# Second relation table kept as high and low float32r parts, gathered and multiplied as 512 columns

## What was changed

The second table's row grows from 256 to 512 numbers: a float32r high part and the remainder as a low part. ScalarE writes the high part from PSUM, VectorE subtracts it from PSUM for the low part (`rows_low`, four instructions for a block, placed behind the one-hots of a later block), and the store (`send`) goes out in four pieces of a block, from a buffer that now holds one block (both parts) where it held two. Layer 2 gathers 2 KB rows into a ring of 8 groups where it had 16, and multiplies the one-hot, now float32r, with 512 float32r columns in one product for each tile, where it had a float32 product over 256 columns. VectorE adds the two halves of the sum with one instruction more for each block. Layer 1's gather and aggregation stay as they were.

```diff
-RG = 16
+RG = (16, 8)
+REUSED = NG - min(RG)
...
-        self.table = [dram(f"table{l}", (NP * R, D), F32) for l in range(2)]
+        self.table = [dram(f"table{l}", (NP * R, (1 + l) * D), F32) for l in range(2)]
...
-        self.width = D + 1 if l == 0 else D
-        self.ring = s.sb("ring", [P, RG, TPG, ROW])
+        self.rg = RG[l]
+        self.row = D if l == 0 else 2 * D
+        self.width = D + 1 if l == 0 else 2 * D
+        self.ring = s.sb("ring", [P, self.rg, TPG, ROW if l == 0 else 2 * D])
         self.col = s.sb("col", [P, P])
-        self.oh = s.sb("oh", [P, HALF, TPG // HALF, P])
+        self.oh = s.sb("oh", [P, HALF, TPG // HALF, P], F32 if l == 0 else F32R)
+        self.tiles = self.ring if l == 0 else self.ring[:, :, :, :].bitcast(F32R)
...
-                eng.indirect_dma_start(self.ring[:, q % RG, t, 0:D], None, self.g.table[self.l][:, :],
+                eng.indirect_dma_start(self.ring[:, q % rg, t, 0:self.row], None, self.g.table[self.l][:, :],
                                        bass.IndirectOffsetOnAxis(ap=self.g.idx[:, at:at + 1], axis=0)
-                                       ).then_inc(self.landed[q % RG], 16)
+                                       ).then_inc(self.landed[q % rg], 16)
...
-                                          self.ring[:, ds(q & (RG - 1), 1), t, 0:self.width].rearrange("p o n -> p (o n)"),
+                                          self.tiles[:, ds(q & (self.rg - 1), 1), t, 0:self.width].rearrange("p o n -> p (o n)"),
...
+    EARLY = 0
...
-        rows = wr
+        rows = wr[:, :, :].rearrange("p a (n r i d) -> p (a n) r i d", n=NC // 2, r=R // NC, i=2)
...
+            def rows_low(lo, hi):
+                for n in range(lo, hi):
+                    reach(eng, hi_ok)
+                    V.tensor_tensor(rows[:, n, :, 1, :].bitcast(F32R), pm[:, n, 0:CW].rearrange("p (r d) -> p r d", d=D),
+                                    rows[:, n, :, 0, :], ALU.subtract).then_inc(lo_ok, 1)
+
             def step(b, k, prev):
                 agg.onehots(eng, b, seq)
+                if b > 1:
+                    rows_low(EARLY, NC)
                 if prev:
                     low_part(1 - k)
                     keys(1 - k)
@@ -688,6 +703,8 @@
                 front(k)
                 if b == NB - 1:
                     low_part(k)
+                if prev:
+                    rows_low(0, EARLY if b < NB - 1 else NC)
...
-                    eng.wait_ge(rows_ok, b)
+                    eng.wait_ge(lo_ok, NC * b)
...
-            def store(b, k):
-                reach(eng, stored[k], 16)
+            def store(b):
                 for n in range(NC):
+                    reach(eng, stored[n], 16)
                     reach(eng, chunk_ok)
-                    ins = nc.scalar.copy(rows[:, k, n * CW:(n + 1) * CW], pm[:, n, 0:CW])
-                    if b == NB - 1 and n == NC // 2 - 1:
-                        ins.then_inc(half_ok, 1)
-                        reach(eng, half_ok)
-                        eng.dma_start(table_rows(g, 1, b)[:, 0:R * D // 2], rows[:, k, 0:R * D // 2]).then_inc(stored[k], 16)
-                ins.then_inc(rows_ok, 1)
-                reach(eng, rows_ok)
-                lo = R * D // 2 if b == NB - 1 else 0
-                eng.dma_start(table_rows(g, 1, b)[:, lo:], rows[:, k, lo:]).then_inc(stored[k], 16)
+                    nc.scalar.copy(rows[:, n, :, 0, :].bitcast(F32R),
+                                   pm[:, n, 0:CW].rearrange("p (r d) -> p r d", d=D)).then_inc(hi_ok, 1)
+
+            def send(b, lo, hi):
+                for n in range(lo, hi):
+                    reach(eng, lo_ok)
+                    eng.dma_start(table_rows(g, 1, b)[:, n * 2 * CW:(n + 1) * 2 * CW],
+                                  rows[:, n, :, :, :].rearrange("p r i d -> p (r i d)")).then_inc(stored[n], 16)
...
+                if b > 1:
+                    send(b - 2, EARLY, NC)
                 if prev:
-                    store(b - 1, 1 - k)
+                    store(b - 1)
...
+                    send(b - 1, 0, EARLY if b < NB - 1 else NC)
...
-            store(NB - 1, (NB - 1) % 2)
+            store(NB - 1)
+            send(NB - 1, 0, NC)
+            for n in range(NC):
+                reach(eng, stored[n], 16)
...
+        xl = s.sb("xl", [P, D])
...
-                    ins = V.tensor_tensor(xb[:, j, :], xb[:, j, :], bo[:, :], ALU.add)
+                    V.scalar_tensor_tensor(out=xb[:, j, :], in0=agg.pagg[:, j, 0:D], scalar=g.dinv[:, ds(n - 1, 1)],
+                                           in1=xb[:, j, :], op0=ALU.mult, op1=ALU.add)
+                    ins = V.scalar_tensor_tensor(out=xl[:, :], in0=agg.pagg[:, j, D:2 * D], scalar=g.dinv[:, ds(n - 1, 1)],
+                                                 in1=bo[:, :], op0=ALU.mult, op1=ALU.add)
...
-                    ins = V.scalar_tensor_tensor(out=xb[:, j, :], in0=agg.pagg[:, j, 0:D], scalar=g.dinv[:, ds(n - 1, 1)],
-                                                 in1=xb[:, j, :], op0=ALU.mult, op1=ALU.add)
+                    eng.sem_inc(agg.agg_free, 1)
+                    ins = V.tensor_tensor(xb[:, j, :], xb[:, j, :], xl[:, :], ALU.add)
...
-                    eng.sem_inc(agg.agg_free, 1)
```

More of the change, by code:

```diff
@@ L86, in __init__ @@
         self.bound = s.sb("bound", [1, P], I32)
-        self.reuse = s.sb("reuse", [1, NG - RG], I32)
+        self.reuse = s.sb("reuse", [1, REUSED], I32)
         self.iota = s.sb("iota", [P, P])
@@ L162, in startup @@
         bni = s.sb("bni", [P, NB + 1], I32)
-        uio = s.sb("uio", [1, NG - RG], I32)
-        ush = s.sb("ush", [1, NG - RG], I32)
+        uio = s.sb("uio", [1, REUSED], I32)
+        ush = s.sb("ush", [1, REUSED], I32)
         idi = s.sb("idi", [P, P], I32)
@@ L262, in _ @@
             eng.iota(b128i[:, :], [[1, 1]], base=0, channel_multiplier=P).then_inc(io, 1)
-            eng.iota(uio[:, :], [[1, NG - RG]], base=2, channel_multiplier=0).then_inc(io, 1)
+            eng.iota(uio[:, :], [[1, REUSED]], base=2, channel_multiplier=0).then_inc(io, 1)
             eng.iota(g.nodei[:, :], [[P, NB]], base=0, channel_multiplier=1).then_inc(io, 1)
@@ L322, in edges @@
                 V.tensor_copy(bi[:, :], bf[:, :]).then_inc(bi_ok, 1)
-                seq(V.tensor_scalar(ush[:, :], dl[0:1, TPG - 1:(NG - RG) * TPG:TPG], 7, None, ALU.logical_shift_right))
+                seq(V.tensor_scalar(ush[:, :], dl[0:1, TPG - 1:REUSED * TPG:TPG], 7, None, ALU.logical_shift_right))
                 seq(V.tensor_tensor(g.reuse[:, :], ush[:, :], uio[:, :], ALU.add))
@@ L497, in __init__ @@
         self.groups_in, self.gate, self.ring_ok = sems["groups_in"], sems["gate"], sems["ring_ok"]
-        self.landed = [s.sem(f"landed{j}") for j in range(RG)]
+        self.landed = [s.sem(f"landed{j}") for j in range(self.rg)]
         self.agg_ok, self.agg_free = sems["agg_ok"], sems["agg_free"]
@@ L508, in count @@
     def count(self, eng, between=None):
+        rg = self.rg
         for q in range(NG):
-            eng.wait_ge(self.landed[q % RG], 16 * sum(min(TPG, NT - p * TPG) for p in range(q % RG, q + 1, RG)))
+            eng.wait_ge(self.landed[q % rg], 16 * sum(min(TPG, NT - p * TPG) for p in range(q % rg, q + 1, rg)))
             eng.sem_inc(self.groups_in, 1)
@@ L516, in gather @@
     def gather(self, eng):
+        rg = self.rg
         for q in range(NG):
-            if q >= RG and q % FREE == 0:
-                last = eng.value_load(self.g.reuse[0:1, q + FREE - 1 - RG:q + FREE - RG], min_val=2, max_val=NG + NB)
+            if q >= rg and q % FREE == 0:
+                last = eng.value_load(self.g.reuse[0:1, q + FREE - 1 - rg:q + FREE - rg], min_val=2, max_val=NG + NB)
                 eng.wait_ge(self.pairs, last)
@@ L533, in begin @@
         if self.l == 0:
-            for j in range(RG):
+            for j in range(self.rg):
                 ins = self.nc.vector.memset(self.ring[:, j, :, D:ROW], 1.0)
@@ L611, in gnn_first @@
         xn_ok, xT_ps, high_ok, low_ok, split_ok = (s.sem(n) for n in ("xn_ok", "xT_ps", "high_ok", "low_ok", "split_ok"))
-        chunk_ok, half_ok, rows_ok = (s.sem(n) for n in ("chunk_ok", "half_ok", "rows_ok"))
+        chunk_ok, hi_ok, lo_ok = (s.sem(n) for n in ("chunk_ok", "hi_ok", "lo_ok"))
         p_ok, p_free, kt_ok, er_ok, kf_ok, kv_done = (s.sem(n) for n in (
@@ L616, in gnn_first @@
         kept = [s.sem(f"kept{k}") for k in range(2)]
-        stored = [s.sem(f"stored{k}") for k in range(2)]
+        stored = [s.sem(f"stored{n}") for n in range(NC)]
         dve_own = g.dve_own
@@ L710, in _ @@
             keys((NB - 1) % 2)
+            rows_low(0, NC)
             agg.end(eng)
@@ L834, in step @@
                 nc.scalar.activation(kr[:, k, :], kt[:, k, :], ACT.Relu).then_inc(er_ok, 1)
+                if prev:
+                    send(b - 1, 0, EARLY if b < NB - 1 else NC)
+            for n in range(NC):
+                eng.sem_inc(stored[n], 16)
             for k in range(2):
```

(7 more changed lines are left out.)

## The computation

```python
xn = layernorm(x)                          # 6250 nodes x 256
for l in range(2):                         # 8 relations, 100000 edges, dst sorted
    W = einsum('rb,bio->rio', coeffs[l], bases[l])
    h = einsum('ni,rio->rno', x_l, W)      # the "table": 8 rows of 256 for each node
    msg = h[edge_type, src] * deg_inv[dst][:, None]
    agg = segment_sum(msg, dst, 6250)
    x_l = agg + x_l @ self_loops[l]        # relu after the first layer
x = x + x_l + linear_attention(xn)
x = x + expert_ffn(layernorm(x))           # top-1 of 32 experts
```

## Baseline

| what | value |
|---|---|
| measured time | 3384.87 us median of 3 (3381.06 to 3385.8) |
| the profiled execution | 3376.37 us, span 3374.5 us |
| PE / PEld / DVE / ACT / POOL busy, share of span | 71% / 52% / 32% / 19% / 49% |
| startup, 0 to 337 us | granted PE clock 0.99, DMA share 0.67, 226 GB/s |
| inside layer 1, 1000 to 1300 us | PE busy 234.94 us, clock 0.86, DMA share 0.39, 127 GB/s |
| inside layer 2, 2300 to 2600 us | PE busy 192.53 us, clock 0.77, DMA share 0.30, 89 GB/s |

### Profiler output for the unedited kernel

The page is one execution under the profiler, slowest core; times in us unless marked ns, Lnnn a source line. Parts: engine busy times, 40 slices in busy tenths (PEclk is TensorE's granted clock), DMA queues, the critical chain, the costliest instruction groups (busy, mean ns, idle before and its releaser), DMA issues. The chain is left out here.

```text
span 3374.5 us, 38868 instructions
## 1 busy us (share of the span) xinstructions
PE 2401.8 (71%) x9732; PEld 1742.8 (52%) x9732; DVE 1069.0 (32%) x3122; ACT 625.1 (19%) x1391; POOL 1642.5 (49%) x1712
## 2 busy tenths in 40 slices
PE   7999357777777777778792666666666666677287
PEld 4788235555555555555561444444445444455165
DVE  3787022222222222222230233333333333334133
ACT  4455101111111111111120011111111112110033
POOL 0000555555555555555507555555555555551544
PEclk9999668888888888888895777777777777778587
DMA  8764433333333333333323233332233332331531
GB/s 228 245 238 195 139 99 128 125 127 128 126 126 126 126 126 125 125 125 126 126 84 112 82 90 89 91 90 87 87 89 91 91 90 87 89 88 32 173 106 53
DMA packets 159893, 397.30 MB, mean 118 GB/s; under 512 B 34926, under 2 KB 92241, under 8 KB 145932
## 3 DMA queue, kind: packets, MB, share of 16 engines
q0 software_dynamic: 81648, 219.65, 21.9%
q10 hardware_dynamic: 35772, 124.12, 9.5%
q1 hardware_dynamic: 42337, 51.93, 5.4%
HBM read 260.70 MB, written 138.94 MB: 118 GB/s over the span
## 5 line engine op out<-in xcount | busy, mean ns | idle before, releaser
L524 POOL DMA_INDIRECT gnn_ring<-table,g_idx x1564 | 1507.2, 964 | 1391.4 <-PE gnn_pagg L567 664.6
L567 PE MATMUL gnn_pagg<-gnn_ring,gnn_oh 128*128 x3904 | 1212.0, 459 | 460.6 <-issue 406.1
L567 PEld LDWEIGHTS gnn_pagg<-gnn_ring,gnn_oh 128*128 128x128 f32 x3904 | 836.9, 228 | 865.6 <-issue 739.6
L551 DVE TENSOR_TENSOR gnn_oh<-gnn_col,g_dst 128x256 f32<-128x256 f32 x976 | 409.3, 425 | 1438.1 <-DVEq L50 1201.1
L809 ACT COPY second_wr<-gnn_pm 128x512 f32<-128x512 f32 x196 | 102.2, 598 | 1094.6 <-DMA pre_rows<-wrel 1029.0
L1089 ACT ACTIVATE gnn_qe<-gnn_pq,gnn_bq 128x128 f32<-128x128 f32 x98 | 36.0, 368 | 1061.5 <-remote 1014.4
L726 PE MATMUL gnn_po<-gnn_ws,g_xT 128*128 128x256 f32 x196 | 77.4, 454 | 132.3 <-issue 131.9
L404 PE MATMUL pre_psum<-pre_whigh,pre_high 128*128 128x512 f32 x392 | 158.5, 404 | 7.1 <-ACT pre_rows L458 4.5
L338 DVE SCALAR_TENSOR_TENSOR second_wr<-pre_bs,pre_cr,second_wr 128x512 f32<-128x512 f32 x232 | 159.3, 745 | 2.8
L753 PE MATMUL gnn_pm<-gnn_whigh,gnn_high 128*128 128x512 f32 x392 | 157.3, 401 | 2.5 <-issue 1.7
L753 PE MATMUL gnn_pm<-gnn_whigh,gnn_low 128*128 128x512 f32 x392 | 153.5, 391 | 3.1 <-issue 3.1
(11 more groups left out here) (179 smaller groups left out, 2418.3 us busy)
## 6 DMA issues: line engine op xcount, KB each, us to landing
table<-pre_rows ACTq DMA_DIRECT2D x49, 1024.0 KB
table<-second_wr ACTq DMA_DIRECT2D x48, 1024.0 KB
gnn_ring<-table,g_idx POOLq DMA_INDIRECT x1564
bucket<-gnn_zrow SPq DMA_DIRECT2D x16, 650.0 KB
g_xT<-bucket SPq DMA_DIRECT2D x20, 520.0 KB, 6.9
pre_bs<-in_L_gnn_bases SPq DMA_DIRECT2D x32, 240.0 KB
pre_bs<-in_L_gnn_bases SPq DMA_DIRECT2D x30, 256.0 KB
x1T<-gnn_x1T ACTq DMA_DIRECT2D x49, 128.0 KB
```

The source lines that it names most:

```text
L524: eng.indirect_dma_start(self.ring[:, q % RG, t, 0:D], None, self.g.table[self.l][:, :], bass.IndirectOffsetOnAxis(ap=self.g.idx[:, at:at ...
L551: self.nc.vector.tensor_tensor(self.oh[:, h, :, :], self.col[:, :].unsqueeze(1).to_broadcast([P, n, P]), self.g.dst[:, ds(q * TPG + h * n, ...
L567: mm = nc.tensor.matmul(pagg[:, k, 0:self.width], self.oh[:, h, i, :], self.ring[:, ds(q & (RG - 1), 1), t, 0:self.width].rearrange("p o n ...
```

## Measured

Run time went down by 1.6%.

| | before | after |
|---|---|---|
| median | 3385.34 us (3381.06 to 3386.79) | 3339.24 us (3321.47 to 3346.15) |
| profiled span | 3374.5 us | 3340.5 us |

The ratio is 0.9844 with a 95% interval of 0.9815 to 0.9873: 1.6% faster, which is 53 us, or 46 us by the medians, where 120 us were forecast.

A forecast was written before the change was run, and what follows sets the result against it. It took TensorE and the gather to limit layer 2 in turns, the gather's 20 us a block capping the gain. 3385 - 155 (layer 2) + 35 (layer 1 and last store) = 3265 us, range 3140 to 3400.

The forecast's parts named there:

- the gain of layer 2: Layer 2: 0.9 us off each of about five TensorE visits a block, 220 us in 49 blocks, of which 155 kept.
- the gather's 20 us: Layer 2, GpSimd: gathers of 16 tiles need 20 us a block, capping the gain at 6.3 us a block, 310 us.
- The products' own price: Layer 2, TensorE: a 512-column float32r product starts every 0.22 us, so four need 0.9 us, 1.2 us with the one-hot handover.
- The ring of half as many groups: Layer 2: the ring holds half as many groups, one reason to keep only 155 us; no size of its own.
- The gather's doubled traffic: Layer 2: doubled rows bring DMA traffic of 89 GB/s near 226 GB/s and should lengthen TensorE's gaps; no separate size.
- More time at half clock: Layer 2: a less busy TensorE spends more time at half clock, one reason to keep 155 us; no separate size.
- Layer 1's sum: Layer 1: four VectorE subtractions, mostly hidden, cost 0.6 us a block, 30 us, plus 5 us for the larger last store.
- The case that was to end at 3440 us: Doubled rows cost layer 2 4 us a block, layer 1 waits on stores: about 3440 us; any slower result had chance 0.19.

## Looking back

### Why the prediction was right in direction and too large in size

The forecast was 3265 us, from 155 us won in layer 2 and 35 us lost in layer 1 and its last store; measured were 3339 us.

**The main cause: in layer 2 the block's time is set by the gather's issue plus a pause, and few of the products stand in that pause.** GpSimd issues 16 gathers of a block in 20.0 us, before and after. Towards the end of that burst TensorE's semaphore updates reach the other engines late: a query product that ended at 2118.6 us was seen by ScalarE at 2130.5 us, 2.8 us after GpSimd's last issue, when VectorE and TensorE came back as well. Then one pair of one-hots and one product must pass before a ring slot is free and the next burst starts. Faster products shortened only this last piece: the pause went from 6.6 to 5.4 us, while the products of a block fell by 4.0 us, from 12.7 to 8.7. Issuing every product of the changed kernel twice, about 220 us of work, cost 66 us; halving the products again saved nothing measurable (3332 against 3339 us). Once a block's first group is done before the standstill, only a single product remains on the path.

**The step that failed is the gain of layer 2, the 155 us kept of 220 us.** The prediction took 0.9 us from each of about five visits a block (a visit is TensorE's work on one group for one block), 220 us in all, and kept 155 us of them after taking off for traffic, ring and clock. It took the time of the visits as the block's limit and the gather's 20 us as a distant floor. Measured is that layer 2 became 67 us shorter in the two profiles: 27 us of these are the shorter remainder after the last gather, which belongs to the ring, and 46 us are shorter pauses, less some 6 us of slower gathers. The smaller ring alone had made the pauses 17 us longer, so that about 63 us, an estimate from these two figures, are the products' own share. TensorE had idled about 7 us a block before the change, in gaps without a wait that the profile shows, and the prediction said of these that nothing shown explains them. Most of the saving went into this idle time: from 2000 to 2900 us TensorE idled 446.5 us where it had idled 316.3, and of 4.0 us saved a block the block became 1.1 us shorter. The products' own price was right, 0.23 us for 512 columns at full clock.

**The ring of half as many groups was booked as a cost and is a gain.** The kernel before with only the ring cut to 8 groups took 3371 us against 3393 us measured beside it. GpSimd's waits grew by 17 us, but a deep ring leaves more groups for TensorE to sum after the last gather, 52.6 us of remainder instead of about 26. By the medians 21 of the measured 46 us come from here, by the profiles 9 us.

**The gather's doubled traffic was booked as a cost and costs nothing measurable.** With only 1 KB of each row gathered the changed kernel took 3336 against 3339 us, at 93 instead of 175 GB/s. GpSimd's issue of a gather takes 0.95 us for either row length, and the share of the DMA engines was 0.62 at 175 GB/s.

**More time at half clock came, and was cheap.** The mean granted clock of the whole run fell from 0.82 to 0.79 and in layer 2 from 0.78 to 0.70; the group after a standstill still runs at 0.5, 2.07 us where one at full clock takes 1.3. The only product of it that stands before the freed slot costs 0.8 us.

**Layer 1's sum came out.** Forecast were 30 us for four subtractions a block and 5 us for the larger last store. The subtractions take 0.68 us each, the keys come late, and TensorE waits up to 0.7 us a block for them, which it did not before; layer 1's sums took 24 us longer and the border to layer 2 9 us longer. No run changed layer 1 alone, so that the subtractions are the cause is read from these waits and not tested, and so is that the single buffer for the table rows held little up. As a cross-check, 66 us for halved products and 21 for the ring, less 33 for layer 1 and its border, make 54, against 46 by the medians and 53 by the ratio.

**The case that was to end at 3440 us did not come:** it needed gathers that wait on the DMA engines and a layer 1 that waits on its stores. The run with half the gathered bytes shows no cost of traffic, and layer 1 with its border lost no more than 33 us.

What stays open is why TensorE's updates come late. In the changed kernel VectorE's 44 waits of more than 3 us between 1900 and 3000 us all ended 2.6 to 3.6 us after GpSimd's last issue, and with half the bytes it was 2.5 to 3.8 us. With GpSimd silent for 2.9 us after every eight gathers, TensorE's longest wait for one-hots was 4.7 instead of 10.8 us; but there about half of the releases came 0.2 to 0.6 us before the last issue ended. So the late updates go with GpSimd's bursts of gathers, and neither the end of the burst nor the landing of its last group is by itself what lets them go. In the kernel before, TensorE itself also slowed down in this stretch, to half a product every 1.4 to 3.5 us, with the one-hots ready. Whether it is the writing of descriptors, the semaphore updates of the gathers' own landings or something else wasn't tried.

### What to carry to other kernels

Before a cheaper product is priced, follow one block through all engines: if several engines resume within half a microsecond of each other in block after block, they may all wait for one event, and then only work between that event and the next hand-over counts. Price a ring by what it leaves to do after the last transfer, not only by the waits that it spares. A stretch of idle time that the prediction can't explain belongs in its list of rivals, with the case that the saving disappears into it.

### What the runs showed of the hardware

- TensorE's semaphore updates reached their waiters some 12 us after the reported end of the instruction while GpSimd issued gathers back to back. VectorE's did not: the one-hots that it wrote from 2119.61 to 2120.37 us, in the same burst, were multiplied from 2120.38 us on.
- An indirect DMA of 128 rows costs GpSimd 0.95 us plus 0.30 us until the next, with rows of 1 KB and with rows of 2 KB, and the DMA engines followed at 175 GB/s with a share of 0.62.
- In the Trainium skill, "Perfetto Trace Analysis", section "DMA Instruction — SWDGE (GPSIMD)", the reported end of a GpSimd DMA is the end of its descriptor generation and not of the data's movement. The trace agrees: in the run in which GpSimd waits for its own last group before every second one it stood still for 2.9 us after the end of its last issue until that group had landed.
